# Query normalisation moved from VectorE to ScalarE, with a new order of all units

## What was changed

`Q_NORM` is issued by ScalarE in place of VectorE: eight activations of 128x128, each with its own column of reciprocals as the scale, in place of one multiplication of 128x1024 with a broadcast. Its semaphore, and the wait of the transposes behind it, go from `q_dve` to `q_act`. The opening and all four strings of units are written in a new order; the opening and the first of the four are shown.

```diff
     (0, 1): (
-        "Wo0 S2 XT0 L2- H3- L3- XT1 M2 V1- P0- P1- Qgate- S3 r0- r1- E2 T0 T1 n0- n1- H1 L0 P2- P3- C- M3 L1 R2 O- T2 E3 L2 R3 s0 "
-        "KV0 T3 P0 T4 Qnorm T5 P1 N2 N3 H3 H5 L3 L4 m0 P2 QG0 L5 Qmax T6 T7 e0 r0 Qrope Qe0 P3 H7 QG1 Qe1 n0 P4 P5 s1 s2 L6 m1 e1 "
-        "P6 L7 m2 T0+ Qrsum Qgate+ H0+ r1 L0+ P7 n1 S3+ T1+ e2 T2+ XT2 H1+ XT3 L1+ H2+ L2+ KV1 M3+ QT0 C R2+ QT1 E3+ O KV2 KV3+ "
-        "T3+ H3+"
+        "L0- L1- e0- XT0 XT1 T2- V1- P0- T3- s1- S2 H2- H3- m1- P1- KV0 Qmax N3- L2- T0 T1 e1- L3- L0 P2- M2 Qgate- H1 P3- C- E2 "
+        "L1 r0- r1- T2 T3 H3 O- S3 R2 n0- Qnorm s0 n1- P0 T4 L2 L3 M3 m0 T5 L4 E3 R3 P1 H5 P2 P3 T6 e0 QG0 Qe0 Qrope T7 N2 N3 L5 "
+        "L6 s1 s2 m1 e1 r0 Qrsum r1 m2 XT2 QG1 T0+ H7 n0 Qe1 L7 n1 T1+ XT3 P4 P5 H0+ e2 L0+ S3+ M3+ R2+ H1+ KV1 QT0 T2+ L1+ E3+ "
+        "P6 P7 C H2+ s0+ s1+ m0+ N2+ e0+ L2+ T3+ O Wo0 R3+ r0+ H3+ L3+ m1+ N3+ Qgate+ QT1 KV2 KV3+ P0+ P1+ e1+ P2+ Kmax+ n0+"
     ),
...
 START = (
-    "Wkv XT0 XT1 XT2 XT3 Wq KV0 KV1 KV2 KV3 Kmax Kln Kgate QP0 QP1 QP2 GS0 Kexp Krec GS1 GE Kdecay Krope Krsum QP3 QP4 QP5 "
-    "QP6 QP7 Kgrow Kscale Qrope Qmax Qe0 ST0 Qe1 Qrsum KT0 KT1 Qgate QT0 QT1 KG0 S0 M0 E0 S1 M1 Qrope' E1 S2 M2 E2 S3 M3 KG1 "
-    "s0 Qnorm R0 E3 m0 N0 R1 Qmax' QG0 QG1 s1 m1 R2 R3 Qrsum' s2 e0 N1 Qe0' r0 m2 Qe1' e1 r1 N2 N3 n0 n1 QT0' QT1' e2 ST1"
+    "Wkv XT0 XT1 XT2 XT3 Wq KV0 KV1 KV2 KV3 Kmax Kln QP0 QP1 QP2 Kexp Kgate GS0 GS1 Kgrow GE Kdecay Krope QP3 QP4 QP5 QP6 "
+    "Krec Krsum QP7 Qmax Qrope KT0 Kscale Qrsum Qe0 Qe1 Qmax' KT1 QT0 QT1 S0 M0 S1 E0 M1 E1 Qrope' Qgate S2 M2 KG0 E2 S3 M3 "
+    "R0 R1 ST0 s0 N0 E3 N1 s1 m0 m1 Qnorm R2 R3 N2 KG1 QG0 QG1 s2 Qrsum' e0 r0 e1 r1 m2 Qe0' QT0' N3 n0 ST1 n1 Qe1' e2 QT1'"
 )
 
 
@@ -216,7 +215,7 @@
         "K_DECAY": {"k_dve": 1, "k_act": 1, "k_pool": 1}, "K_SCALE": {"k_pool": 1}, "K_GROWTH": {"k_act": 1},
         "K_ROPE": {"k_dve": 1, "k_pool": 2}, "K_ROPE_SUM": {"k_dve": 2},
         "Q_ROPE": {"q_dve": 1, "q_pool": 2}, "Q_ROPE_SUM": {"q_dve": 2},
-        "Q_MAX": {"q_dve": 1}, "Q_EXP": {"q_act": 1}, "Q_GATE": {"q_dve": 1, "q_pool": 1}, "Q_NORM": {"q_dve": 1},
+        "Q_MAX": {"q_dve": 1}, "Q_EXP": {"q_act": 1}, "Q_GATE": {"q_dve": 1, "q_pool": 1}, "Q_NORM": {"q_act": 1},
     }[name]
 
 
@@ -533,7 +532,7 @@
                     after(pe, "q_dve", ("Q_ROPE_SUM", step[2]))
                     transposes(q_rot, step[1], bank, full)
                 if name == "QG_TURN":
-                    after(pe, "q_dve", ("Q_NORM", step[2]))
+                    after(pe, "q_act", ("Q_NORM", step[2]))
                     transposes(q_soft, step[1], bank, full)
                 if name == "SCORES":
                     (g, h, u), t = step[1:]
@@ -687,6 +686,12 @@
                 if name == "K_DECAY":
                     after(act, "ring_dve", ("GATE_SUM", 1, step[1]))
                     act.activation(k_rot[:, :, :], k_cum[:, :, :], ACT.Exp, scale=-1 / GATE_NORM).then_inc(sems["k_act"], 1)
+                if name == "Q_NORM":
+                    after(act, "q_pool", ("Q_GATE", step[1]))
+                    after(act, "q_dve", ("Q_GATE", step[1]))
+                    for i in range(NT):
+                        last = act.activation(q_soft[:, i, :], q_soft[:, i, :], ACT.Identity, scale=q_rec[:, i:i + 1])
+                    last.then_inc(sems["q_act"], 1)
                 if name == "K_GROWTH":
                     after(act, "q_pool", ("Q_GATE", step[1] * G - 1))
                     after(act, "ring_dve", ("GATE_SUM", 1, step[1]))
@@ -877,10 +882,6 @@
                 if name == "Q_GATE":
                     after(dve, "q_act", ("Q_EXP", step[1], 1))
                     dve.reciprocal(q_rec[:, :], q_sum[:, :]).then_inc(sems["q_dve"], 1)
-                if name == "Q_NORM":
-                    after(dve, "q_pool", ("Q_GATE", step[1]))
-                    after(dve, "q_dve", ("Q_GATE", step[1]))
-                    dve.tensor_tensor(q_soft[:, :, :], q_soft[:, :, :], bcast(q_rec), ALU.mult).then_inc(sems["q_dve"], 1)
 
             walk(dve, "vector", handle)
 
```

## The computation

```python
qs = jax.nn.softmax(q, axis=-1)
ks = jax.nn.softmax(k, axis=-1)
gl = jax.nn.log_sigmoid(g) / GATE_NORM
sq, sk = _apply_rotary(q, cos, sin), _apply_rotary(k, cos, sin)
def step(S, inp):
    q_t, k_t, v_t, g_t = inp
    S = S * jnp.exp(g_t)[..., None] + k_t[..., None] * v_t[..., None, :]
    return S, jnp.einsum('bhk,bhkv->bhv', q_t, S)
_, o_gla = jax.lax.scan(step, S0, (qs, ks, v, gl))
attn = jax.nn.softmax(jnp.where(causal, (sq @ sk.T) * scale, min), axis=-1)
o = 0.5 * (attn @ sv) + 0.5 * o_gla
x = layernorm(x + o @ Wo)
x = layernorm(x + moe(x))     # 8 experts, 2 chosen, and a shared part
```

## Baseline

| | before |
|---|---|
| time, median of 3 runs | 1342.06 us (1340.71 to 1342.53) |
| the profiled execution: its own time / its span | 1342.31 us / 1340.5 us |
| TensorE matmul busy | 1277.8 us (95%) x8340 |
| VectorE busy | 1021.7 us (76%) x2073 |
| ScalarE busy | 854.8 us (64%) x2166 |
| GpSimd busy | 900.7 us (67%) x724 |
| mean granted TensorE clock | 0.99 |

### Profiler output for the unedited kernel

How to read it: one execution, slowest core, us unless ns; L and a number is a source line. 1 busy time by engine, 2 the same in 40 slices (tenths; PEclk the granted TensorE clock), 3 DMA queues, 4 the chain that set the end, 5 groups by cost and what they waited for, 6 DMA issues and landing times. The chain is left out here.

```text
span 1340.5 us, 24240 instructions
## 1 busy us (share of the span) xinstructions
PE 1277.8 (95%) x8340; PEld 1142.1 (85%) x8340; DVE 1021.7 (76%) x2073; ACT 854.8 (64%) x2166; POOL 900.7 (67%) x724
## 2 busy tenths in 40 slices
PE   6699999999999999999999999999999699999997
PEld 5589899889989888989889989988888578888886
DVE  3898988889888998898989898888987555333233
ACT  5677767676867786778677776767666355323232
POOL 1687777787878777887778777778787145424332
PEclk9899999999999999999999999999999899999999
DMA  5000000000001000000000000000002100000000
GB/s 176 1 16 17 9 17 1 25 2 17 1 25 33 17 1 24 1 17 17 9 1 17 17 9 17 1 17 1 9 1 111 59 1 0 17 0 17 1 17 16
DMA packets 19897, 25.38 MB, mean 19 GB/s; under 512 B 3504, under 2 KB 16048, under 8 KB 19392
## 3 DMA queue, kind: packets, MB, share of 16 engines
q1 hardware_dynamic: 19776, 23.83, 5.5%
HBM read 21.73 MB, written 2.10 MB: 18 GB/s over the span
## 5 line engine op out<-in xcount | busy, mean ns | idle before, releaser
L916 POOL TENSOR_TENSOR probs<-probs,row_rec 128x128 f32<-128x128 f32 (+7 forms) x256 | 321.9, 1265 | 77.2 <-DVE row_rec L843 74.5
L921 POOL TENSOR_TENSOR pt_l<-pt_full,pt_h 128x512 fp32r<-128x512 f32 (+3 forms) x256 | 266.0, 1048 | 124.2 <-ACT pt_h L715 123.6
L704 ACT ACTIVATE probs<-s_bank,row_negmax 128x128 f32<-128x128 f32 (+7 forms) x256 | 189.5, 741 | 50.4 <-DVE row_negmax L838 49.5
L838 DVE CUSTOM_DVE_ANT_0 s_bank<-s_bank,causal 128x128 f32<-128x128 f32 (+7 forms) x256 | 192.3, 759 | 26.9 <-PE s_bank L549 26.7
L561 PE MATMUL ring<-ident,probs 128*128 128x128 f32 x1152 | 175.7, 274 | 3.0 <-DVE q_tl L748 0.7
L715 ACT ACTIVATE pt_h<-pt_full 128x512 fp32r<-128x512 f32 (+3 forms) x256 | 118.5, 469 | 80.7 <-DVE pt_full L780 75.4
L780 DVE TENSOR_TENSOR pt_full<-ring,tri 128x512 f32<-128x512 f32 (+3 forms) x256 | 121.7, 484 | 44.7 <-PE ring L568 44.2
L561 PEld LDWEIGHTS ring<-ident,probs 128*128 128x128 f32 x1152 | 136.3, 141 | 18.9 <-issue 3.1
L580 PE MATMUL o_bank<-pt_h,v_h 128*128 128x512 f32 (+3 forms) x384 | 146.3, 381 | 5.9 <-POOL pt_l L921 3.6
L549 PE MATMUL s_bank<-k_th,q_th 128*128 128x384 f32 (+5 forms) x384 | 144.5, 376 | 6.0 <-ACT probs L704 4.6
L1398 DVE TENSOR_TENSOR silu<-b_bank,silu 128x512 f32<-128x512 f32 x56 | 38.7, 691 | 142.5 <-PE b_bank L1128 125.5
(11 more groups left out here) (201 smaller groups left out, 3819.8 us busy)
## 6 DMA issues: line engine op xcount, KB each, us to landing
w_room<-in_L_attn_Wo_dram SPq DMA_DIRECT2D x16, 256.0 KB, 2.8
w_room<-in_L_attn_Wq_dram SPq DMA_DIRECT2D x7, 512.0 KB, 3.7
k_room<-in_xt_dram SPq DMA_DIRECT2D x8, 256.0 KB, 3.9
xs<-_attn_hidden_states_dram SPq DMA_DIRECT2D x1, 2048.0 KB, 10.7
q_room<-in_up_dram SPq DMA_DIRECT2D x1, 1792.0 KB, 6.9
k_room<-in_up_dram SPq DMA_DIRECT2D x1, 1792.0 KB, 10.7
down_raw<-in_down_dram SPq DMA_DIRECT2D x1, 1792.0 KB, 7.3
out_dram<-z SPq DMA_DIRECT2D x3, 512.0 KB, 3.1
```

What stands on the lines that cost most here:

```text
L704: act.activation(in_halves(probs[i], i, (i + 1) * P // 2), in_halves(s_bank[t % 2], i), ACT.Exp, scale=-1.0, bias=neg_max[:, i:i + 1], acc ...
L838: dve.tensor_tensor_reduce(scores, scores, mask, -1.0, 3e38, ALU.add, ALU.min, neg_max[:, i:i + 1]).then_inc(sems["row_max"], 1)
L916: pool.tensor_tensor(probs[i][:, :], probs[i][:, :], row_rec[:, i:i + 1].to_broadcast([P, (i + 1) * P]), ALU.mult).then_inc(sems["norm"], 1)
L921: pool.tensor_tensor(pt_l[:, n % RING, a:], pt_full[:, full_place(step), a:], pt_h[:, n % RING, a:].bitcast(F32), ALU.subtract).then_inc(s ...
```

## Forecast, written ahead of the run

TensorE was taken to bound the kernel where the change acts; savings of 2 us in the opening, 2 us in the long stretch and 0.5 us in the last heads gave 1342.1 - 4.5 = 1337.6 us, 8 times in 10 between 1331 and 1345 us.

## Measured

New time over old: 0.9954, so close to no change.

The changed kernel takes 1336.38 us (median of 15 runs, 1331.32 to 1340.02) against 1342.53 us before (15 runs, 1340.29 to 1343.32): a ratio of 0.9954 with a 95% interval of 0.9943 to 0.9965, or 6.2 us less. The prediction was 1337.6 us.

The account below looks back on a forecast made before the run.

Parts of the forecast that it names:

- No engine overtakes TensorE, and the 54.7 us of VectorE's normalisation don't come off the end directly: Long stretch, 60 to 900 us: VectorE falls from 741 to about 694 us, ScalarE rises from 611 to about 680 us.
- TensorE's idle time, 45.0 us in the attention, is the most that an order can give: TensorE's waits to 1060 us: 20.3, 14.2 and 10.5 us cap any new order's gain; 8.6 us, the identity's load, stays.
- The opening gives 2 us: From 0 to 60 us: listing the query rotation's sum ahead of the query exponentials saves 2 us of two waits, 6.3 us.
- A less loaded VectorE gives 2 us in the long stretch: From 60 to 900 us: a less loaded VectorE may save 2 us of TensorE's 14.2 us of waits.
- The last heads give 0.5 us: From 900 to 1060 us: the last heads may save 0.5 us of TensorE's 10.5 us of waits.
- The way to the other side: All 32 heads: 2.5 us normalisations ahead of ScalarE's copies cost TensorE 0.25 us each, 1350 us; slower by over 0.2%: 0.19.

## Looking back

### Why the prediction was right, and which of its steps were not

**The main cause.** VectorE was relieved, and in the old order that relief is worth about 10 us. With seven eighths of the normalisation left out in the old order, on VectorE, the kernel took 1331.74 us in place of 1341.96 us. ScalarE's work, in the new order, takes some of it back: with seven eighths of it left out there, the kernel took 1333.03 us in place of 1336.38 us, about 3.4 us less. The new order itself, with an eighth of the work in both, stands 1.3 us higher than the old one, no difference within the intervals. Together that is 10.2 - 1.3 - 3.4 = 5.5 us, near the 6.2 us that were measured (1342.53 to 1336.38 us, ratio 0.9954, 0.9943 to 0.9965). The price of 3.4 us rests on two measurements whose intervals touch (0.9915 to 0.9943 and 0.9943 to 0.9965), so its size is rough.

**How the relief reaches TensorE.** In the old order it goes through GpSimd. In the second of a group's eight units GpSimd forms the low parts of the diagonal blocks of probabilities while VectorE normalises; in the group read, two such subtractions took 1.96 us beside the whole normalisation and 1.15 us beside an eighth of it. TensorE waited for such low parts six times in the long stretch, 2.9 us in all, and not once with an eighth. That unit fell from 7.12 to 6.31 us in every group; the third, whose transposes stand behind GpSimd's next multiplication (2.87 us before, 1.89 us with an eighth), fell by 0.3 us. These two make up the whole gain of a group, 1.17 us. GpSimd's subtractions of this size fell from a mean of 1004 to 798 ns there, and to 795 ns in the changed kernel, but the units of the new order can't be matched one by one with the old ones, so the same path isn't shown in it. Why GpSimd is slower beside VectorE's normalisation isn't shown either.

**What the new order does.** It isn't faster by itself: with an eighth of the normalisation, old and new order both stand at a ratio of 0.9929 to the kernel before. It is needed to place ScalarE's blocks of 2.4 us. With the old order and the normalisation on ScalarE the kernel took 1382.77 us, with the new order and the normalisation on VectorE 1360.64 us. The two halves of the change gain only together.

The prediction, step by step:

- *No engine overtakes TensorE, and the 54.7 us of VectorE's normalisation don't come off the end directly.* Held. 256 activations were estimated at 79 us of ScalarE and took 78.2 us, by luck: the estimate used the length of one copy, 308 ns, while these last 395 ns each and overlap. VectorE was put at 694 us of the long stretch and had 702.64 us, ScalarE at 680 us and had 662.15 us.
- *TensorE's idle time, 45.0 us in the attention, is the most that an order can give.* This premise was wrong, though the time didn't come near the bound. From 60 to 900 us TensorE's idle time rose from 14.2 to 16.6 us while the same work took less time. The end of a matmul is modelled, so a short wait behind it can be counted as busy. With an eighth of the normalisation in the old order TensorE's busy time in these 840 us was 829.56 us, 3.8 us more than before, but it issued 5686 matmuls and not 5640; at 825.78/5640 = 0.146 us each, those 46 are 6.7 us of work. The Trainium skill (Perfetto Trace Analysis, "Identifying the Most-Contended Engine") says that matmul busy time is no good measure of how close TensorE is to its roofline, and names the busy time of the weight loads as one to use. The trace agrees: in the changed kernel the weight loads rose from 750.34 to 753.37 us in these 840 us, while matmul busy time fell from 825.78 to 823.40 us.
- *The opening gives 2 us.* Missed. The first unit of 512 queries ended 0.9 us later, and the two waits for rotated queries, which the new order was to shorten, still last 6.3 us. With the old opening put back before the new units the kernel took 1337.47 us, no different within the intervals.
- *A less loaded VectorE gives 2 us in the long stretch (the units that end up to 905 us).* 2.3 us were measured, of the size forecast, but as a balance of larger parts: freeing VectorE alone gave 7.0 us in the old order, the new order with an eighth of the work took 4.0 us longer than that, in part by falls of TensorE's clock, and the rest of ScalarE's work 0.8 us more.
- *The last heads give 0.5 us.* This is the term that was mis-sized: the last eleven units gave 5.2 us (147.15 to 141.90 us). About 2.2 us of that came with VectorE's relief alone in the old order, and the rest with the new order of these units; with an eighth of the work in both, the new order is 3.9 us shorter there and 4.0 us longer in the long stretch.
- *The way to the other side: ScalarE's blocks of normalisation ahead of its copies hold TensorE's banks, 0.25 us a head, 1350 us.* That ScalarE's blocks hold TensorE is real, but it depends on the order. In the old order the kernel became 40.9 us slower, 1.3 us a head, five times the price set. The wait was another one at first: TensorE waited 30.6 us for the normalised queries themselves, and for a bank, that of the scores, which ScalarE's exponentials read, 8.8 us (4.6 us before). In the new order the changed kernel hides most of it.

The sum came out near the result (1337.6 against 1336.38 us) by luck: the opening came out 2.9 us worse and the last heads 4.7 us better than their terms, and these misses partly cancelled.

**Why the old order couldn't carry it.** In it TensorE waited 30.6 us for normalised queries. When those transposes were given more room, the waits went to 29.0 us for ScalarE's exponentials and the time stayed (1383.97 us). This fits a loss of ScalarE's place in its sequence, and not of one wait: its instructions are issued in the listed order, and a block of 2.4 us holds what stands behind it. It isn't shown to the end, as that edit also put one normalisation ahead of exponentials. The Trainium skill (PSUM — Partial Sum Buffer, "Engine vs sequencer instructions") calls the queues of ScalarE, VectorE and GpSimd strictly first in, first out; the wait that moved from one reader of ScalarE to another agrees.

**Left open.** By which hand-overs TensorE gains in the new order isn't settled, in its last eleven units above all, and how much of the time the falls of TensorE's clock take in a typical run isn't either. No order other than these was tried, apart from the one small edit.

### What to carry to other kernels

Where engines run fixed sequences, judge a move of work from one engine to another together with the order it gets: here the move alone cost 40.9 us and gained 6.2 us with a new order. To price the move, leave most of the moved work out on either side; the two times (10.2 us and 3.4 us here) bound what the move can bring and what is still unhidden. Read TensorE's progress from when its units of work end, not from its idle time.

### What the runs showed of the hardware

**ScalarE's pace.** The records of the 256 activations last 395 ns each, but eight of them in a row take 2.45 us (start us, length us):

```profile
508.59 2.45 ACT L693 ACTIVATE q_soft<-q_soft,q_rec 128x128 f32<-128x128 f32 x8
```

So they start 294 ns apart, (2450 - 395) / 7, and neighbours overlap by about 100 ns. The Trainium skill (ScalarE: Activation LUTs, "What ACT_TABLE_LOAD costs") gives 186 ns + 0.833 ns for each element, 93 ns more for an operand of one value per partition, and an overlap of 93 ns back to back; by it I estimate 386 ns for one of 128 elements and 293 ns from one to the next. The trace agrees, with 395 and 294 ns.

**A spot where TensorE's clock falls.** In the changed kernel the granted clock fell to half (1.2 GHz of 2.4 GHz) once in the long stretch. Busy time by stretch, changed kernel, just before and in the fall:

```profile
865.76:870.76 5.00, 4.46 (x34) 3.88 (x33) 5.00 (x7) 4.87 (x22) 3.18 (x3) 1.00 0.00 0
870.76:874.18 3.42, 3.42 (x15) 3.32 (x14) 1.27 (x5) 2.65 (x9) 2.66 (x4) 0.50 0.03 5
```

What TensorE did before it, from the timeline (start us, length us):

```profile
867.22 1.84 PE L516 MATMUL ring<-gate_ends,k_room 128*128 128x2 f32 x16
...
870.41 0.82 PE L468 MATMUL ring<-ident,q_soft 128*128 128x128 f32 x4 [0.55 <-DVE pt_l L794]
```

Sixteen matmuls of two columns and then a wait of VectorE's making. The same matmuls, and a wait of 0.50 to 0.56 us, stand at this place in the other groups too, where the clock stayed up. In the new order with the normalisation on VectorE the clock fell at this place, behind a wait of 0.8 us, in five of six groups, two of which are shown (busy time by stretch):

```profile
376.40:379.80 3.40, 3.40 (x16) 3.30 (x14) 1.30 (x5) 2.59 (x8) 2.44 (x4) 0.50 0.02 5
...
895.30:898.70 3.40, 2.97 (x12) 2.97 (x13) 1.52 (x5) 2.25 (x7) 2.86 (x4) 0.50 0.02 5
```

The profiled execution of the kernel before has no such fall between 60 and 900 us. This goes with the wider spread of the changed kernel's times: its two fastest runs (1331.32 and 1331.76 us) had a mean granted clock of 0.989, and its three runs at 0.984 took 1336.22 to 1340.02 us. What one fall costs can be read from the unit that it falls in. The same unit in the changed kernel, from the end of the carry products before it to the end of its own, in the group before and in the group with the fall:

```profile
729.48 0.88 PE L590 MATMUL o_bank<-qg_t,state 128*128 128x128 f32 x6
...
753.60 1.06 PE L590 MATMUL o_bank<-qg_t,state 128*128 128x128 f32 x8
...
857.12 0.88 PE L590 MATMUL o_bank<-qg_t,state 128*128 128x128 f32 x6
...
882.80 1.06 PE L590 MATMUL o_bank<-qg_t,state 128*128 128x128 f32 x8
```

24.30 us without and 25.86 us with the fall: 1.6 us. In the other four groups the unit took 24.26 to 24.30 us. With the normalisation on VectorE it took 25.25 us in the one group without a fall and 26.61 to 26.85 us in the five with one.
